# Affinities as products of their own ahead of the projections, idle products from the last scatter's issue, and two prefix sums moved up

### Which function is being tuned?

```
xn = layernorm(x)                                  # x: 8 sequences x 512 tokens x 128
# attention without softmax: 16 heads of 8, keys and queries normalised, causal, scaled by beta
q, k, v = xn @ Wq, xn @ Wk, xn @ Wv ; beta = sigmoid(xn @ Wb + bb)
s = (tril(beta * l2norm(q) @ l2norm(k).T) @ v) @ Wo
# mixture of 8 experts, one expert for each token
aff = xn @ centroids.T ; eid = argmax(aff) ; alpha = sigmoid(aff[eid])
xln = layernorm(xn) * ln_g[eid] + ln_b[eid]
ffn = relu(xln @ w1[eid] + b1[eid]) @ w2[eid] + b2[eid]
out = x + s * silu(xn + alpha * ffn)
```

### Which lines change?

The wide matrix loses its last 8 columns (408 becomes 400). The centred centroids get a product and a copy of their own, and every group's affinities come from small products with them, into banks 3 and 6; the projections keep three banks instead of four. VectorE multiplies the best affinity by the row's scale in all groups. The orders of TensorE, ScalarE and VectorE are rewritten: transposes and ranks come earlier between the projections, and the ranks of the last group come ahead of the last projections and of the bias products. A scatter waits for its own tile's normalised rows, not for the group's. GpSimd gives a signal after the last scatter's issue; TensorE then runs 14 idle products, waits for the scatters, and runs 8 more (6 before). The two prefix sums of the first attention tile move between the last slots' products.

```diff
-        w_raw = m[:, 0:PW]
+        w_raw = m[:, 0:WW]
-        affs = [aff_ps] + [proj[:, n, CE:CE + E] for n in GROUPS[1:]]
-        ranks_ps = [bank[:, 6 + i % 2, E * PLACED:E * (PLACED + c)] for i, c in enumerate(counts)]
+        affs = [bank[:, 3 if i % 2 else 6, 0:E * c].rearrange("p (n e) -> p n e", e=E) for i, c in enumerate(counts)]
+        ranks_ps = [bank[:, 7, E * PLACED:E * (PLACED + c)] for c in counts]
...
-                        pool.wait_ge(xn_ok, group.stop)
                         pool.wait_ge(ln_ok, NORMED[i] + 1)
+                pool.wait_ge(xn_ok, n + 1)
...
             for n in range(NT):
                 scatter(n)
+            pool.sem_inc(near_ok, 1)
...
-            def first_affinities():
-                pe.wait_ge(xT_ok, 1)
-                for n in range(TPS):
-                    last = t.matmul(aff_ps[:, n, :], xT[:, n, :], wcat[:, CE:CE + E], start=True, stop=True)
+            def affinities(i):
+                pe.wait_ge(xT_ok, GROUPS[i].stop // TPS)
+                for n in range(GROUPS[i].start, GROUPS[i].stop):
+                    last = t.matmul(affs[i][:, n - GROUPS[i].start, :], xT[:, n, :], wcat[:, CE:CE + E], start=True, stop=True)
                 last.then_inc(aff_ok, 1)
...
-            project_till(4 * TPS)
-            turn_sequence(5)
-            project_till(5 * TPS)
-            ranks(2)
-            turn_sequence(6)
-            project_till(6 * TPS)
-            turn_sequence(7)
-            project_till(7 * TPS)
-            ranks(3)
-            project_till(NT)
+            turn_sequence(5)
+            project_till(2 * TPS + 2)
+            affinities(3)
+            project_till(3 * TPS + 2)
+            ranks(3)
+            turn_sequence(6)
+            turn_sequence(7)
+            project_till(4 * TPS)
+            affinities(4)
+            project_till(5 * TPS + 2)
+            ranks(4)
+            project_till(NT)
...
             for e in range(E):
-                if e == 3:
-                    ranks(4)
                 last = biases(e)
...
             pe.wait_ge(pos_ok, len(GROUPS))
+            pe.wait_ge(near_ok, 1)
+            stay_awake(14)
             pe.wait_ge(scat_in, 16 * NT)
-            stay_awake(6)
+            stay_awake(8)
...
+                    if s == SLOTS:
+                        pe.wait_ge(hT_ok, SLOTS - 2)
+                        pe.wait_ge(kv_ok, 1)
+                        sums(0, 0)
+                    if s == SLOTS + 1:
+                        pe.wait_ge(hT_ok, SLOTS - 1)
+                        sums(0, 1).then_inc(pre_ok, 1)
                     product(s - 2, experts[(s - 2) % 4])
...
-                if i:
-                    dve.wait_ge(pj_ok, n.stop)
-                else:
-                    dve.wait_ge(aff_ok, 1)
+                dve.wait_ge(aff_ok, i + 1)
...
-                if not i:
-                    link(v.tensor_tensor(mx[:, n], mx[:, n], root2[:, 0, n], ALU.mult), meanwhile)
+                link(v.tensor_tensor(mx[:, n], mx[:, n], root2[:, 0, n], ALU.mult), meanwhile)
```

More of the change, by code:

```diff
@@ L28 @@
 CE = CB + H
-PW = CE + E
+WW = CE + E
+PW = CE
 RN, RALPHA, RSC2, RID, RS = 0, D, D + 1, D + 2, D + 3
@@ L77, in build @@
         proj = sb("proj", [P, NT, PW])
-        wcat = sb("wcat", [D, PW])
+        wcat = sb("wcat", [D, WW])
         wo_sb = sb("wo_sb", [D, D])
@@ L175, in build @@
         xT_ps = [bank[:, i, :].rearrange("p (j t) -> p j t", j=TPS) for i in (4, 5)]
-        small_ps = bank[:, 7, 0:(2 + FC) * E]
+        small_ps = bank[:, 6, 0:(2 + FC) * E]
         cent_ps = bank[:, 7, (2 + FC) * E:(3 + FC) * E]
+        centred_cent_ps = bank[:, 7, 0:E]
         centred_ps = bank[:, 0, 0:PW]
@@ L183, in build @@
         s_ps = [bank[:, 7, 0:D]] * (NT - LAG + 1) + [bank[:, i, 0:D] for i in (4, 5, 0)]
-        aff_ps = bank[:, 6, 0:E * TPS].rearrange("p (n e) -> p n e", e=E)
-        affs = [aff_ps] + [proj[:, n, CE:CE + E] for n in GROUPS[1:]]
-        ranks_ps = [bank[:, 6 + i % 2, E * PLACED:E * (PLACED + c)] for i, c in enumerate(counts)]
-        total_ps = bank[:, 6 + (len(GROUPS) - 1) % 2, 2 * E * PLACED:2 * E * PLACED + E]
+        affs = [bank[:, 3 if i % 2 else 6, 0:E * c].rearrange("p (n e) -> p n e", e=E) for i, c in enumerate(counts)]
+        ranks_ps = [bank[:, 7, E * PLACED:E * (PLACED + c)] for c in counts]
+        total_ps = bank[:, 7, 2 * E * PLACED:2 * E * PLACED + E]
         bias_ps = bank[:, 0:2, :].rearrange("p i c -> p (i c)")
@@ L193, in build @@
         y_ps = [bank[:, i, 0:D] for i in (6, 7)]
-        names = """w_in cent_in cent_T cent_ok centre_ok centred centred_ok root_ok small_in bb_in wo_in ffn_in iota_ok const_ok small_T small_ok dv
+        names = """w_in cent_in cent_T cent_ok centre_ok cent_mm aff_w_ok centred centred_ok root_ok small_in bb_in wo_in ffn_in iota_ok const_ok small_T small_ok dv
             sums_ok var_ok rough_ok ln_ok xn_ok xT_ps_ok xT_ok aff_ok pj_ps_ok pj_ok sq_ok sum_ok
             mx_ok gate_ln alpha_ok oh_ok rank_ok pos_ok logit_ok pl beta_ok ss_ok rn_ok
-            bv_ok v_ok q_ok tables_ok bias_ps_ok bias_ok scat_in pad_in
+            bv_ok v_ok q_ok tables_ok bias_ps_ok bias_ok near_ok scat_in pad_in
             kv_ok pre_ok m_ok red_ok qT_ps_ok qT_ok st_ps_ok st_ok aT_ps_ok aT_ok s_ps_ok
@@ L202, in build @@
         S = {n: sem(n) for n in names.split()}
-        (w_in, cent_in, cent_T, cent_ok, centre_ok, centred, centred_ok, root_ok, small_in, bb_in, wo_in, ffn_in, iota_ok, const_ok, small_T, small_ok, dv,
+        (w_in, cent_in, cent_T, cent_ok, centre_ok, cent_mm, aff_w_ok, centred, centred_ok, root_ok, small_in, bb_in, wo_in, ffn_in, iota_ok, const_ok, small_T, small_ok, dv,
          sums_ok, var_ok, rough_ok, ln_ok, xn_ok, xT_ps_ok, xT_ok, aff_ok, pj_ps_ok, pj_ok, sq_ok, sum_ok,
          mx_ok, gate_ln, alpha_ok, oh_ok, rank_ok, pos_ok, logit_ok, pl, beta_ok, ss_ok, rn_ok,
-         bv_ok, v_ok, q_ok, tables_ok, bias_ps_ok, bias_ok, scat_in, pad_in,
+         bv_ok, v_ok, q_ok, tables_ok, bias_ps_ok, bias_ok, near_ok, scat_in, pad_in,
          kv_ok, pre_ok, m_ok, red_ok, qT_ps_ok, qT_ok, st_ps_ok, st_ok, aT_ps_ok, aT_ok, s_ps_ok,
@@ L436, in out_proj @@
                 act.wait_ge(pj_ps_ok, n + 1)
-                a.activation(proj[:, n, :], bank[:, n % 4, 0:PW], ACT.Copy, scale=root2[:, 0, n:n + 1]).then_inc(pj_ok, 1)
+                a.activation(proj[:, n, :], bank[:, n % 3, 0:PW], ACT.Copy, scale=root2[:, 0, n:n + 1]).then_inc(pj_ok, 1)
             put = [0]
@@ L448, in _ @@
             a.copy(w_raw[:, CE:CE + E], cent_ps).then_inc(cent_ok, 1)
+            act.wait_ge(cent_mm, 1)
+            a.copy(wcat[:, CE:CE + E], centred_cent_ps).then_inc(aff_w_ok, 1)
             rough_scales(0)
+            out_xT(1)
             act.wait_ge(centred, 1)
-            a.copy(wcat[:, :], centred_ps).then_inc(centred_ok, 1)
-            out_xT(1)
+            a.copy(wcat[:, 0:PW], centred_ps).then_inc(centred_ok, 1)
             gates_of_tokens(0)
+            out_proj_till(2)
+            out_xT(2)
+            out_xT(3)
+            gates_of_tokens(1)
             out_proj_till(TPS)
-            out_xT(2)
             rough_scales(1)
             out_proj_till(2 * TPS)
-            out_xT(3)
+            gates_of_tokens(2)
+            out_xT(4)
+            out_xT(5)
+            out_proj_till(2 * TPS + 2)
+            rough_scales(2)
+            out_proj_till(3 * TPS + 2)
+            gates_of_tokens(3)
+            out_xT(6)
+            out_xT(7)
+            out_proj_till(5 * TPS)
+            act.wait_ge(pj_ok, TPS)
+            squares(0)
+            out_proj_till(5 * TPS + 2)
+            gates_of_tokens(4)
+            out_proj_till(6 * TPS)
+            act.wait_ge(pj_ok, 2 * TPS)
+            squares(1)
+            out_proj_till(NT)
             act.wait_ge(small_T, 1)
@@ L462, in _ @@
             a.mul(nb1_sb[:, :, :].rearrange("p e c -> p (e c)"), small_ps[:, 2 * E:], -1.0).then_inc(small_ok, 1)
[L463 to L479, removed]
             act.wait_ge(pj_ok, NT)
[L481 to L484, removed]
+            squares(2)
             gates_of_keys(0)
+            squares(3)
             for b in range(SEQS_HALF, SEQS):
@@ L579, in project @@
                     pe.wait_ge(xT_ok, n // TPS + 1)
-                if n >= 4:
-                    pe.wait_ge(pj_ok, n - 3)
-                t.matmul(bank[:, n % 4, 0:PW], xT[:, n, :], wcat[:, :], start=True, stop=True).then_inc(pj_ps_ok, 1)
+                if n >= 3:
+                    pe.wait_ge(pj_ok, n - 2)
+                t.matmul(bank[:, n % 3, 0:PW], xT[:, n, :], wcat[:, 0:PW], start=True, stop=True).then_inc(pj_ps_ok, 1)
             def ranks(i):
@@ L587, in ranks @@
                 pe.wait_ge(oh_ok, i + 1)
-                if i >= 2:
-                    pe.wait_ge(pos_ok, i - 1)
+                if i:
+                    pe.wait_ge(pos_ok, i)
                 t.matmul(ranks_ps[i], ones[:, :], taken[i][:, :, 1:], start=True, stop=False)
```

(67 more changed lines are left out.)

### Where does the old version spend its time?

How to read it: one execution, slowest core, us unless ns; L and a number is a source line. 1 busy time by engine, 2 the same in 40 slices (tenths; PEclk the granted TensorE clock), 3 DMA queues, 4 the chain that set the end, 5 groups by cost and what they waited for, 6 DMA issues and landing times.

```text
span 245.0 us, 4626 instructions
## 1 busy us (share of the span) xinstructions
PE 207.1 (85%) x1211; PEld 155.1 (63%) x1211; DVE 194.4 (79%) x450; ACT 100.1 (41%) x290; POOL 158.1 (65%) x177
## 2 busy tenths in 40 slices
PE   4899698352045998999999999889999999999993
PEld 3555357242044998999999989545556555565552
DVE  6778962019994888998566667699999999999995
ACT  3579797000984564554455352221222222212221
POOL 3054377737500044655555878899999999999942
PEclk9999999957557999999999999999999999999998
DMA  4887111101355766677776550139000100010011
GB/s 120 252 254 251 37 44 49 51 33 44 98 160 152 220 174 159 182 230 214 201 227 200 164 157 25 36 97 249 21 24 21 32 23 24 21 32 23 21 56 54
DMA packets 28281, 27.15 MB, mean 111 GB/s; under 512 B 3736, under 2 KB 20563, under 8 KB 28256
## 3 DMA queue, kind: packets, MB, share of 16 engines
q1 hardware_dynamic: 25392, 22.40, 32.4%
q0 software_dynamic: 2272, 4.25, 5.2%
q10 hardware_dynamic: 592, 0.21, 0.3%
HBM read 19.96 MB, written 7.34 MB: 111 GB/s over the span
## 4 chain that ended last, share of the span: by engine, by line
DVE 44%; PE 36%; another core or an unknown queue 5%; issue 4%; SPq 4%; ACT 3%; DMA 1%; DVEq 0%; POOL 0%; ACTq 0%; POOLq 0%
DVE m L1013 16%; DVE attn L1020 15%; PE bank L712 14%; PE bank L721 14%; ACT proj L437 2%; DVE state L1018 2%; DVE row L844 2%; DVE st L799 2%; PE bank L704 2%; PE bank L582 2%; SPq L266 2%; SPq L267 2%; PE bank L568 1%; DMA rows<-expert_rows 1%
## 5 line engine op out<-in xcount | busy, mean ns | idle before, releaser
L346 POOL DMA_INDIRECT token_gates<-xT,rows x39 | 40.1, 1028 | 47.4 <-ACT xT L523 26.9
L675 PE MATMUL bank<-kv,tri 128*128 128x512 f32 x128 | 63.0, 594 | 0.0
L336 POOL TENSOR_TENSOR kv<-proj 128x1024 f32<-128x1024 f32 x32 | 62.4, 1956 | 0.1
L326 POOL DMA_INDIRECT expert_rows<-row,pos_i x32 | 31.5, 986 | 31.2 <-issue 15.1
L721 PE MATMUL bank<-w_sb,hT 128*128 x312 | 41.8, 277 | 2.6 <-DVE z L1043 2.5
L712 PE MATMUL bank<-xlT,w1s 128*128 128x128 f32 x312 | 42.5, 280 | 0.0
L1034 DVE TENSOR_TENSOR hT<-bank,nb_sb 128x512 f32<-128x512 f32 x39 | 26.9, 689 | 19.6 <-PE bank L712 10.2
L1013 DVE TENSOR_TENSOR m<-bank,proj 128x1024 f32<-128x1024 f32 x32 | 39.2, 1225 | 2.9 <-PE bank L675 1.5
L721 PEld LDWEIGHTS bank<-w_sb,hT 128*128 128x128 f32 x312 | 37.9, 192 | 3.9 <-issue 3.9
L712 PEld LDWEIGHTS bank<-xlT,w1s 128*128 128x128 f32 x312 | 39.2, 197 | 0.2 <-ACT xlT L516 0.2
L1020 DVE TENSOR_REDUCE attn<-m 128x128 f32<-128x1024 f32 x32 | 38.8, 1212 | 0.3
(11 more groups left out here) (148 smaller groups left out, 299.4 us busy)
## 6 DMA issues: line engine op xcount, KB each, us to landing
w1s<-in_L_ffn_w SPq DMA_DIRECT2D x39, 256.0 KB
rows<-expert_rows SPq DMA_DIRECT2D x39, 65.5 KB
row<-token_gates SPq DMA_DIRECT2D x8, 256.0 KB, 4.8
out_dram<-xin SPq DMA_DIRECT2D x32, 64.0 KB, 1.5
token_gates<-xT,rows POOLq DMA_INDIRECT x39
expert_rows<-pad_rows SPq DMA_DIRECT2D x8, 65.5 KB
xin<-in_L_attn_x SPq DMA_DIRECT2D x2, 256.0 KB, 3.4
xin<-in_L_attn_x SPq DMA_DIRECT2D x1, 512.0 KB, 3.8
```

The costliest lines, as they stand in the source:

```text
L326: g.indirect_dma_start(table[:, :], bass.IndirectOffsetOnAxis(ap=pos_i[:, n:n + 1], axis=0), row[:, n, :], None).then_inc(scat_in, 16)
L336: g.tensor_tensor(kv[:, n % KB, :].rearrange("p (h e d) -> p h e d", d=DH, h=H), k3.unsqueeze(2).to_broadcast([P, H, DH, DH]), v3.unsqueez ...
L346: g.indirect_dma_start(gates[:, :], bass.IndirectOffsetOnAxis(ap=rows[:, s % RL, RID:RID + 1].bitcast(I32), axis=0), gate[:, s % RG, :], N ...
L675: return t.matmul(prefix[:, n % 2, half * BANK:(half + 1) * BANK], tri[:, :], kv[:, n % KB, half * BANK:(half + 1) * BANK], start=True, st ...
```

### How long did it take before?

| | |
|---|---|
| time, median of 3 runs | 248.41 us (248.34 to 251.12) |
| the profiled execution's own time, and its span | 246.85 us, 245.0 us |
| busy: TensorE, VectorE, ScalarE, GpSimd | 207.1, 194.4, 100.1, 158.1 us |
| the chain that ended last, by engine | VectorE 44%, TensorE 36%, unknown queue 5%, issue 4%, SyncE's queue 4% |
| the 32 scatters (L326) | 31.5 us busy, 31.2 us idle before them |

### Faster or slower?

The edit cost 1.2% of the run time.

The kernel became slower: 252.47 us median (250.07 to 253.73) against 249.08 us for the kernel before in the same runs, a ratio of 1.0123 with a 95% interval of 1.0086 to 1.0159. The profiled execution took 251.53 us, its span is 249.7 us.

What follows compares the result with a forecast made beforehand. Up to the first hidden product a chain of scatters, slot tables and SyncE's loads was taken to bound the kernel, not an engine's work. 248.4 - 7 (tables) - 1 (idle products) - 1 (prefix sums) = 239 us, range 230 to 246.

Steps and rivals of the forecast that it cites:

- the idle products: First slots' products: 3.5 us stood at a granted clock of 0.56; about 1 us of it comes back.
- the prefix sums: Attention's start: VectorE's first multiplication waited 1.46 us for the first prefix sums; moving them between products gains about 1 us.
- the tables gain 6 us if the wait stays, 14 if it goes, 7 in the mean: Slot tables: 6 us from idle ahead of groups 1 and 2, some 14 without VectorE's wait; mean taken as 7.
- the 12.62 us wait: VectorE's wait before copying the last group's counts; releaser unnamed, ends shortly after group 3's scatters run out.
- that case: Slot tables, if VectorE again stands until 24 scatters are out: they gain only 6 us.
- The other case: Slot tables, without VectorE's 12.62 us wait: they come some 14 us sooner.
- SyncE's 13.6 us: From slot tables at 59.2 to first row load at 72.84: SyncE's pads and weight loads, 13.6 us.
- The strongest way to the other side: Slot tables: wait moves behind last places, until all 32 scatters have run; tables near 63, 250 us; slower given 0.08.

Runs made afterwards that it cites:

- the early part alone: Changed kernel without its late parts: 6 idle products after the scatters, first tile's prefix sums behind the last product; 253.4 us, 1.0173 of the kernel before.
- the late parts alone: Kernel before plus 14 and 8 idle products from the last scatter's issue and prefix sums between the last products; 247.1 us, 0.9937 of before.
- all scatters in one stream: All 32 scatters held until the last group's places are known: 270.29 us in the changed kernel, 264.26 us in the kernel before, one run each.

### Why was the prediction wrong?

The prediction said 239 us, 230 to 246: 7 us from earlier slot tables, 1 us from the idle products, 1 us from the prefix sums. The kernel took 252.47 us, 1.2% more than before.

**The main cause.** Up to the first rows of the slots, both kernels hang on a hold that GpSimd's own scatters put on the other engines. Some microseconds into a long unbroken stream of scatters, TensorE's results reach the engines that wait for them late, and SyncE's steps, and some of TensorE's, take 0.70 us or multiples of it. In both kernels VectorE's long wait ended only when the stream had run out: at 50.84 us for products that had ended at 44.90, before at 53.77 for products that ran at 42.09. Letting every four scatters land before the next four took VectorE's wait from 14.18 to 4.58 us in the changed kernel and from 12.62 to 1.16 us in the kernel before. The tables came 11.3 and 11.6 us sooner, and both kernels took the same time, 245.93 and 245.64 us, since in both the first rows then waited for the scatters to land. The change removed a wait for projections that wasn't what the last places stood for: with the pauses the last group's maximum started at 40.10 us in the changed kernel and at 39.12 in the kernel before, so products of their own brought the affinities no sooner. The stream kept its hold until group 3's scatters were out (48.16 us, before 51.17), and the wait ended 2.7 us behind that (before 2.6).

**Why it became slower and not merely no faster.** The difference of the two traces adds up: -2.9 us for the earlier end of the wait, +4.8 us for the work that stands behind it (5.6 us from the maximum to the last places, before 0.8 us from the counts; with pauses between the scatters the first is still 5.0 us), +2.3 us for SyncE's steps at 0.70 us beside the last eight scatters (16.1 us from tables to rows, before 13.8), +1.3 us for the landing of the first rows, -1.4 us up to the attention's first multiplication, +0.7 us from there to the end; together 4.7 us of span. With the early part alone the kernel took 253.4 us, 1.0173 of before, and with the late parts alone 247.1 us, 0.9937. That the hold fell on an earlier step of the chain is read from the traces of two kernels with the early part (50.84 and 51.53 us, both at the maximum); no run moved that step by itself. A rival stands: with the pauses, where the long wait is gone, the changed kernel's tables were later by 2.2 us (49.59 against 47.42), about as much as the 1.9 us without them. So some of the loss up to the tables may be the new order's own; no run separates the two.

**The step that failed: the tables gain 6 us if the wait stays, 14 if it goes, 7 in the mean.** The prediction saw the 12.62 us wait, said that its releaser wasn't known and that it ended shortly after group 3's scatters, and so had the right condition: VectorE again stood until 24 scatters were out. But it took that wait to stand at the same step of the chain as before. In its place: group 3's scatters were out 3.0 us sooner and not 6, and the work left behind the wait grew by 4.8 us. The sum for that case is a loss of 1.9 us. The scatters fell short because group 2's still stood 3.10 us for ScalarE, which started on their last value at 27.51 us; with pauses between the scatters it did so at 24.07, so the first stream already held the engines back. The other case, with the wait gone, was too large as well: the changed kernel with pauses had its tables 9.4 us sooner than the kernel before (49.59 against 59.03), not 14, and gained 1.5% of the time.

**SyncE's 13.6 us were taken as fixed.** The prediction let SyncE's padding writes and weight loads follow the tables in the same time as before. They took 16.1 us in the changed kernel (13.8 before, counted from the same instruction); with all scatters in one stream beside them, the padding writes alone took 35.84 us in the changed kernel and 18.26 in the kernel before, instead of 8.96.

**The idle products, 1 us: nothing, in this kernel.** These are the products that TensorE runs for nothing but its clock, so that the first slots don't start at half of it. The condition they wait for, the last scatter's issue, was met before TensorE's bias products were done; the rows came late for SyncE's sake. So all 22 ran at once, 3.6 us of nothing followed, and the granted clock stood at 0.50 (1.2 of 2.4 GHz) from 82.6 to 86.0. The Trainium skill, "TensorE: Matmul & The Clock Gate", section "Part 1: The HAM clock gate", says that the engine's default is the lower clock and that activity releases it; the trace agrees, 1.00 from 72.5 to 81.3, 0.50 from 82.6 to 86.0 behind the idle stretch, and 1.00 again from 86.0, with TensorE at work all the while. On the kernel before, where SyncE was sooner, the same idle products ended 1 us ahead of the first transposes, and the first hidden products took 1.16 us instead of 2.08; from the first rows to the attention's first multiplication it was 80.6 us there, 0.8 less than in the changed kernel.

**The prefix sums, 1 us: right.** They moved ahead of the attention, whose first multiplication had waited for them. From the first rows to the attention's first multiplication the time fell from 82.8 to 81.4 us, by 1.4, with the wait of 1.46 us gone.

**The strongest way to the other side was the right direction by another road.** The prediction named a road to a slower kernel: the wait moves behind the last places and lasts until 2.6 us after all 32 scatters have run, with the tables near 63 and 250 us in all. The wait stayed ahead of the places and of the last eight scatters; the tables ended at 61.1.

### What carries over to other kernels?

When several engines wait at the same time and the releaser isn't named, find out what else runs in that stretch, and when it stops, before counting on a change of order; here both waits ended some 2.6 us after a stream of scatters, and two lines that paused the stream gave 1.4 to 1.5%, in the old order as in the new. By these traces, moving work ahead of a hold gains only if the whole chain gets ahead of it: a chain that is cut one step earlier is released at the same moment and has more left to do. Idle products that keep the clock up must hang on the wait that ends last, not on one that used to.

### What did the runs show of the hardware?

I had not expected that GpSimd's scatters slow engines that don't wait for them. The signs: steps of 0.70 us or multiples on TensorE (44 to 53.7 us before; 58 to 90 us with all scatters in one stream) and on SyncE; a start not with the stream but some 6 to 11 us into it (in the kernel before the stream of groups 2 and 3 begins at 31.14 and what TensorE does from 42.1 on is seen late; in the changed kernel the last stream begins at 57.22 and SyncE's pace breaks at 63.6); an end 1 to 4 us behind it. VectorE and ScalarE kept their pace: beside all scatters in one stream (from 45.7 us) neither idled as much as 1 us at a time from 52 to 59 us. Streams of four scatters between pauses brought VectorE's long waits in neither order.

It isn't the DMA engines' time: from 36 to 60 us in the kernel before the scatters' packets took 13.4% of the 16 engines. Nor is it the loading of code, of which that stretch has one packet. The Trainium skill, "DMA: Bandwidth & Descriptors", section "Queues, rings and completion order", has each DMA engine go round its queues packet by packet, by which one queue wouldn't shut out another; no run here shows what else the scatters occupy. That they are the cause is shown, by the runs that paused or moved them; what they and the other engines' steps share is open. Every execution here was traced, so no run shows whether the hold is as long in one that isn't.
